# Placing the moving operands of the 256-column products off multiples of 512 bytes in SBUF

**Profile.** How to read it: one execution, slowest core, us unless ns; L and a number is a source line. 1 busy time by engine, 2 the same in 40 slices (tenths; PEclk the granted TensorE clock), 3 DMA queues, 4 the chain that set the end, 5 groups by cost and what they waited for, 6 DMA issues and landing times.

```text
span 1311.8 us, 18591 instructions
## 1 busy us (share of the span) xinstructions
PE 1304.6 (99%) x7278; PEld 1143.5 (87%) x7278; DVE 844.0 (64%) x1558; ACT 527.0 (40%) x991; POOL 250.0 (19%) x213
## 2 busy tenths in 40 slices
PE   8999999999999999999999999999999999999998
PEld 8999998888888888888888888888888888888887
DVE  6776656756666576656675577557675666565556
ACT  6776653333343333333343334333333343243332
POOL 2656640202011020202020202011020202020200
PEclk9999999999999999999999999999999999999999
DMA  9454810020202020101102020202020101102000
GB/s 293 133 157 147 228 56 33 2 72 1 73 2 73 1 73 1 58 17 28 47 2 73 1 72 2 73 0 73 2 72 1 57 17 34 41 1 72 0 17 16
DMA packets 73583, 69.56 MB, mean 53 GB/s; under 512 B 7050, under 2 KB 64792, under 8 KB 73368
## 3 DMA queue, kind: packets, MB, share of 16 engines
q1 hardware_dynamic: 72924, 68.11, 17.2%
q10 hardware_dynamic: 572, 0.28, 0.1%
HBM read 51.27 MB, written 17.10 MB: 52 GB/s over the span
## 4 chain that ended last, share of the span: by engine, by line
PE 98%; ACT 1%; DVE 1%; DMA 0%; issue 0%; ACTq 0%; DVEq 0%
PE bank L1193 31%; PE bank L1194 31%; PE bank L1195 31%; PE bank L1319 2%; PE bank L1246 2%; PE bank L1297 1%; PE bank L1239 1%; DMA kv<-in_fside_BxSxS 0%; ACT prob L654 0%; PE bank L1284 0%; ACT kT_hi L638 0%; ACT qT_hi L637 0%; DVE q L850 0%; DVE x_out L1137 0%; PE bank L1326 0%
## 5 line engine op out<-in xcount | busy, mean ns | idle before, releaser
L1065 DVE TENSOR_TENSOR act_a<-silu_a,bank 128x512 f32<-128x512 f32 x128 | 87.6, 685 | 212.4 <-PE bank L1195 195.8
L745 ACT ACTIVATE br_hi<-act_br 128x512 fp32r<-128x512 f32 x128 | 80.9, 632 | 188.4 <-DVE act_br L1076 188.4
L738 ACT ACTIVATE silu_b<-bank 128x512 f32<-128x512 f32 x128 | 76.2, 596 | 187.9 <-PE bank L1195 187.1
L581 POOL TENSOR_TENSOR t_lo<-t_in,t_hi 128x512 fp32r<-128x512 f32 x32 | 40.6, 1290 | 553.2 <-ACT t_hi L725 553.2
L1193 PE MATMUL bank<-w2T_hi,s_hi 128*128 128x256 f32 x512 | 145.2, 284 | 0.0
L1195 PE MATMUL bank<-w2T_hi,s_lo 128*128 128x256 f32 x512 | 145.0, 283 | 0.0
L1194 PE MATMUL bank<-w2T_lo,s_hi 128*128 128x256 f32 x512 | 144.9, 283 | 0.0
L1073 DVE TENSOR_TENSOR act_b<-silu_b,bank 128x512 f32<-128x512 f32 x128 | 87.9, 687 | 81.6 <-PE bank L1195 80.6
L734 ACT ACTIVATE silu_a<-bank 128x512 f32<-128x512 f32 x128 | 75.7, 591 | 135.4 <-PE bank L1195 135.3
L600 POOL TENSOR_TENSOR v_lo<-v_full,v_hi 128x512 fp32r<-128x512 f32 x64 | 94.5, 1510 | 137.2 <-ACT v_hi L730 137.2
L1086 DVE TENSOR_TENSOR br_lo<-act_br,br_hi 128x512 fp32r<-128x512 f32 x128 | 104.7, 818 | 5.6 <-ACT br_hi L745 3.1
(11 more groups left out here) (197 smaller groups left out, 3255.9 us busy)
## 6 DMA issues: line engine op xcount, KB each, us to landing
x_in<-in_x SPq DMA_DIRECT2D x32, 256.0 KB, 3.7
t_scratch<-oT SPq DMA_DIRECT2D x32, 256.0 KB, 2.5
t_in<-t_scratch SPq DMA_DIRECT2D x16, 512.0 KB
x_out<-in_x SPq DMA_DIRECT2D x16, 512.0 KB, 3.9
kv<-in_fside_BxSxS SPq DMA_DIRECT2D x31, 256.0 KB, 3.4
out<-x_out SPq DMA_DIRECT2D x30, 256.0 KB, 3.9
rho<-scale_scratch SPq DMA_DIRECT2D x16, 256.0 KB
rstd<-scale_scratch SPq DMA_DIRECT2D x16, 256.0 KB
```

Source lines behind the costliest of these rows:

```text
L738: nc.scalar.activation(silu_b[:, :], h1_bank[j % 2][:, :], ACT.Silu).then_inc(silu_b_ready, 1)
L745: nc.scalar.activation(br_hi[j % 2][:, :], act_br[j % 2][:, :], ACT.Copy).then_inc(br_hi_ready, 1)
L1065: nc.vector.tensor_tensor(act_a[j % 2][:, :], silu_a[j % 2][:, :], h3_bank[j % 2][:, :], ALU.mult).then_inc(act_a_ready, 1)
```

**Old kernel.**

- median of 3 runs: 1311.74 us (1311.71 to 1311.76)
- the profiled execution's own time: 1313.57 us
- span of the profile: 1311.8 us
- TensorE matmul (PE) busy: 1304.6 us, 99%, 7278 instructions
- TensorE weight load (PEld) busy: 1143.5 us, 87%
- VectorE (DVE) busy: 844.0 us, 64%
- ScalarE (ACT) busy: 527.0 us, 40%
- GpSimd (POOL) busy: 250.0 us, 19%
- chain that ended last: PE 98%
- granted TensorE clock: full (1.00) throughout

**Task.**

```python
# 32 sequences of S=256 tokens, D=256; F=1024, E=8 experts of rank R=16, the top 2 are used; all float32
def attention(query, key, value, stage):
    q = query + braak_embed[stage][..., None]
    attn = softmax(einsum('bsd,btd->bst', q, key))
    return einsum('bst,btd->bsd', attn, value)          # key = value = the side input

def ffn(x):
    t = x * rsqrt(mean(x * x) + EPS) * norm_w
    # weights: top-2 of softmax(t @ gate_w.T), normalised
    h1 = (t @ w1.T)[None] + 2 * einsum('etr,efr->etf', einsum('td,erd->etr', t, a1), b1)
    h3 = (t @ w3.T)[None] + 2 * einsum('etr,efr->etf', einsum('td,erd->etr', t, a3), b3)
    act = silu(h1) * h3
    out_e = einsum('etf,df->etd', act, w2) + 2 * einsum('etr,edr->etd', einsum('etf,erf->etr', act, a2), b2)
    return einsum('te,etd->td', weights, out_e)

out = x + ffn(attention(x, side, side, itok))
```

**Change tried.** The helper `split` takes gaps, in 4-byte words, that it puts ahead of the hi and the lo part. `w2T`, `b2T`, `kT` and `probT` get gaps, so their parts begin 32 to 448 bytes past a multiple of 512 bytes from where they would have begun; a gap ahead of `a2T` and pads behind `b2T`, `kT` and `probT` bring what follows back. The 256 words that the gaps and pads of the constant part add are taken from `pad_t` (304 to 48 words), so the tensors of the second phase stay where they were. No instruction is added or removed.

```diff
-        def split(name, shape, stack=ctx):
-            return sb(stack, name + "_hi", shape, F32R), sb(stack, name + "_lo", shape, F32R)
+        def split(name, shape, stack=ctx, gaps=(0, 0)):
+            parts = []
+            for part, words in zip(("_hi", "_lo"), gaps):
+                if words:
+                    sb(stack, name + part + "_gap", [P, words])
+                parts.append(sb(stack, name + part, shape, F32R))
+            return tuple(parts)
 
         w1T = split("w1T", [P, DC, F])
         w3T = split("w3T", [P, DC, F])
-        w2T = split("w2T", [P, FC, D])
-        a2T = split("a2T", [P, FC, ER])
+        w2T = split("w2T", [P, FC, D], gaps=(16, 24))
+        a2T = split("a2T", [P, FC, ER], gaps=(88, 0))
         a13T = split("a13T", [P, DC, 2, ER])
         b1T = split("b1T", [ER, F])
         b3T = split("b3T", [ER, F])
-        b2T = split("b2T", [ER, D])
+        b2T = split("b2T", [ER, D], gaps=(72, 32))
+        sb(ctx, "pad_b2T", [P, 24])
...
-        sb(ctx, "pad_t", [P, 304])
+        sb(ctx, "pad_t", [P, 48])
...
-        kT = [split(f"kT{k}", [P, DC * S], early) for k in range(2)]
+        kT = [split(f"kT{k}", [P, DC * S], early, ((8, 16), (24, 32))[k]) for k in range(2)]
+        sb(early, "pad_kT", [P, 48])
         prob = [sb(early, f"prob{k}", [P, SC, S]) for k in range(2)]
         value = [split(f"value{k}", [P, SC, D], early) for k in range(2)]
-        probT = [split(f"probT{k}", [P, SC * S], early) for k in range(2)]
+        probT = [split(f"probT{k}", [P, SC * S], early, ((16, 16), (32, 48))[k]) for k in range(2)]
+        sb(early, "pad_probT", [P, 16])
```

**Estimate beforehand.** TensorE, busy for 99% of the span, was taken to bound the kernel; 0 ns x 2,496 matmuls with shifted moving operands gave 1311.5 us, 8 times in 10 between 1298 and 1316.

**After the run.** The edit hardly moved the run time (-0.23%).

The changed kernel takes 1309.28 us (median of 17 runs, 1308.14 to 1310.24) against 1312.28 us for the kernel before on the same chip (17 runs, 1311.71 to 1313.05). The ratio is 0.9977, with a 95% interval of 0.9969 to 0.9984: 3.0 us faster, between 2.1 and 4.1.

The account below looks back on a forecast made before the run.

Parts of the forecast that it names:

- likeliest case: 256-column products with shifted moving operands: no change in pace, 0 ns x 2,496; within 0.2% had chance 0.44.
- the rival: Weight loads and moving reads colliding on multiples of 512 bytes: shift gives back 5 ns each, 12 us; faster 0.38.
- What bounds the kernel: Whole span: TensorE busy for 99% at full clock, chain of waits 98% TensorE; only its matmuls' pace moves the time.
- That nothing speaks for the address, so 0 ns for each matmul,: 256-column products: nothing says the part beyond the columns comes from the starting address; 0 ns x 2,496.
- 13 ns beyond the columns: 256- and 512-column matmuls: each form pays about 13 ns beyond its columns, whatever its length.
- the gate products with `oT`: Products with halves 640 bytes apart, already off multiples of 512: 279 ns, no step between aligned and shifted (277 to 283).
- The one sign of a gain: w2T stretches: first matmul followed after 0.11 us, later after 0.12; load and matmul medians 192 and 283 ns, least 187 and 277.
- The slower side: Shifted moving reads cost one more step, some 2 ns per matmul, 5 us, for 1316.7 us; slower by over 0.2%: 0.18.

**Why the prediction was right in its range and wrong in its likeliest case.**

The main cause is the relative offset of two operands, the bytes between the start of the moving operand and that of the stationary one. Where it was 0 or 256 bytes, successive w2T matmuls started a steady 120 ns apart. The change gave `w2T` offsets of 64 and 160 bytes, and its matmuls then start 118.1 ns apart on the mean (181.47 us for 1536, against 184.38). That is 2.9 of the 4.0 us that the shifted products gave, and the kernel became 3.0 us faster (1309.28 against 1312.28 us). The likeliest case, no change of pace, was therefore wrong; the range held the time because it left room for the rival, a gain of 12 us from reads that no longer collide.

- **What bounds the kernel** was right. TensorE was busy for 99% of the span before and after, the same instructions ran, and every nanosecond of its pace is one of the time. About 2,496 matmuls with 256 columns were to hold 300 us; by their start-to-start times the matmuls on the four shifted operands hold 307 us before the change, the waits at the stretches' edges included.
- **That nothing speaks for the address, so 0 ns for each matmul,** was the step that failed. It took 13 ns beyond the columns for a constant, because 512-column matmuls pay the same, and it took the gate products with `oT`, whose halves lie 640 bytes apart, for a test of shifted operands. They are a poor one: each reads the same tensor at the same start as stationary and as moving operand, and the form is another, 136 columns in plain float32 instead of 256 in float32r. Within their groups of four they start 116 ns apart before and after the change, also where the next load begins 640 bytes away. With all tensors 64 bytes further, moving and stationary alike, the kernel took 1313.39 us and the matmuls stayed at 120.0 ns. With only the stationary operands shifted, the 256-column products gained although their moving operands had stayed on multiples of 512 bytes (w2T 182.01 us instead of 184.38). It is the relative offset of the two that counts, not an address.
- **The one sign of a gain** was the right lead: loads of 192 ns where the least are 187, and a first matmul of a stretch that the next follows sooner, read as a collision of one matmul's moving read with the next one's load. That the two starts matter to one another is shown; that a collision is the reason is not. After the change the median of the `w2T_hi,s_hi` loads is 188 ns, where it was 192. With both `w2T` parts 256 bytes off, the pace stayed at 120 ns and the kernel at 1312.42 us, so the rival's period of 512 bytes is too long: an offset of 256 bytes acts like one of 0. The Trainium skill, "SBUF — State Buffer", section "A bandwidth-pool intuition that's wrong (but worth ruling out)", gives TensorE a second, independent read port for weight loads. The runs here show that the two reads do not leave each other's time alone, whatever the port: with the stationary operands moved and the moving ones in place, w2T went from 184.38 to 182.01 us. The measurement decides.
- **The size of that rival was wrong.** It had 5 ns for each of 2,496 matmuls, 12 us. Measured were 4.0 us / 2,496 = 1.6 ns. The step assumed that every matmul reaches the least value; after the change one w2T matmul in six (247 of 1,536) starts its successor after 113 to 114 ns, nearly all others after 117 to 120. Besides, the 512-column matmuls behind the w2T stretches took back 0.5 us, which the prediction did not count.
- **The slower side**, a shifted start that costs 2 ns each and 5 us in all, did not come about in this change. It exists at other offsets: with only the stationary operands shifted, `w2T_lo,s_hi`, beside which a load 160 bytes off runs, took 123 ns to the next start instead of 120. The same run has it for the 512-column products: with `s` shifted against `a2T` they last 397 ns instead of 389, and that kernel took 1317.28 us against 1312.74. The change left those in place.
- **The number**: 1311.5 us was 2.2 us too high. The range of 1298 to 1316 held the time, and faster by over 0.2% had a chance of 0.38 against 0.44 for no change; the result, 0.23% faster with an interval of 0.16 to 0.31%, lies at that line.

Not settled: what inside TensorE or its reads makes the offset matter. That the operand loaded beside a matmul counts, and not only its own stationary operand, rests on one pair of groups: `w2T_hi,s_hi` at 114 ns and `w2T_lo,s_hi` at 123 ns with the same stationary operand, in the run that shifted the stationary operands. At equal starts the steady start-to-start times are 120.0 ns for 256 columns and 226.7 ns for 512, so a column takes (226.7 - 120.0) / 256 = 0.417 ns, which is 2.4 GHz, the higher of the two levels, at a granted clock of 1.00. By that the columns take 106.7 and 213.3 ns, and 13.3 and 13.4 ns are left; the runs don't say what passes in that time. The Trainium skill, "TensorE: Matmul & The Clock Gate", section "Wait — 56ns, not 53.3ns?", has N / 2.4 + 2.5 ns from one start to the next at the full clock; as an estimate by it a 256-column matmul would take 109.2 ns. No stretch of 256-column matmuls here does: the lowest steady value is 114 ns, for kT where it was given a relative offset of 192 bytes.

**What to carry to other kernels.**

Where a kernel is bound by back-to-back matmuls of one shape, look at the start-to-start times in the timeline and at the weight loads beside them: if the times are all the same and the loads a few ns longer than their least, try another offset between the start of the moving and of the stationary tensor. Try several offsets, one pair at a time, and look at every other product that uses the same tensor: here shifting `s`, which helped a 256-column product by 1.5 ns on the mean, cost 512-column products up to 9 ns. It is worth tenths of a per cent, so it comes last.

**What was not expected of the hardware.**

- The start-to-start time of 256-column matmuls depends on the relative offset of their two operands. For w2T, 0 and 256 bytes give 120.0 ns, 64 bytes 118.2 ns and 160 bytes 119.2 ns on the mean. Shifting both operands together by 64 bytes changes nothing (120.0 ns). The order is not that of the size: probT gained at 32 bytes (48.48 us instead of 49.16) and not at 96 (49.21).
- At 192 bytes the score products reached a steady 114 ns (median for kT, where the kernel before had 120), three times the mean gain of w2T. With the stationary operands shifted, `w2T_hi` begins 64 bytes ahead of the `s_hi` that is loaded beside `w2T_hi,s_hi`, which is 192 bytes if 256 count as 0, and that group too had a steady 114 ns. Both parts of w2T at 192 bytes were not tried; as an estimate from these numbers, (120 - 114) x 1536 = 9 us would be the most that could give.
- Pace has a memory. In the kernel before, the 512-column matmuls behind a stretch of w2T take 234, 236, 228, 232, 231 and 227 ns to the next start (medians of 48 stretches) before they stay at 226 to 227; after the change the first seven take 238, 231, 231, 236, 228, 232 and 231. And `br` products with nothing shifted ran at 233.9 ns on the mean behind shifted `s` products (226.8 before).
